# 256 small fp32 products of the identity on TensorE's 32x32 tiles, ahead of its first transposes, in a recommendation tower with pairwise products

### What is the reference?

```python
e = jnp.stack([tbl_0[ids[:, 0]], ..., tbl_25[ids[:, 25]]], axis=1)     # (2048, 26, 32)
x1 = jnp.einsum('bik,bjk,hij->bhk', e, e, W1) + b1[None, :, None]
x2 = jnp.einsum('bik,bjk,hij->bhk', x1, e, W2) + b2[None, :, None]
z = jnp.sum(jnp.concatenate([x1, x2], axis=1), axis=-1)                # (2048, 256)
h = jnp.concatenate([z, dense_ctx], axis=1)
h = jnp.maximum(h @ W_top1 + b_top1, 0.0)
h = jnp.maximum(h @ W_top2 + b_top2, 0.0)
return h @ W_top3
```

### Which lines change?

When the identity is ready, and before it waits for the dense features, TensorE multiplies 32x32 blocks of the identity with 52 of its columns: 16 rounds over the 16 pairs of a row tile q and a column tile a. The results go to PSUM banks 0 to 3, where nothing reads them; the kernel's own first products there start with `start=True`.

```diff
+WARM, WARM_COLUMNS = 16, 52
...
             eng.wait_ge(ident_ready, 1)
+
+            for n in range(WARM):
+                for a in range(Q):
+                    for q in range(Q):
+                        part = slice(K * q, K * q + K)
+                        nc.tensor.matmul(psum[K * a:K * a + K, q, 64 * (n % 8):64 * (n % 8) + WARM_COLUMNS], ident[part, 0:K],
+                                         ident[part, 0:WARM_COLUMNS], start=True, stop=True)
             eng.wait_ge(dense_ready, 1)
```

### What did one profiled run look like?

The page is one execution under the profiler, slowest core; times in us unless marked ns, Lnnn a source line. Parts: engine busy times, 40 slices in busy tenths (PEclk is TensorE's granted clock), DMA queues, the critical chain, the costliest instruction groups (busy, mean ns, idle before and its releaser), DMA issues.

```text
span 518.2 us, 13706 instructions
## 1 busy us (share of the span) xinstructions
PE 489.7 (94%) x5314; PEld 482.5 (93%) x5314; DVE 453.6 (88%) x1253; ACT 259.8 (50%) x528; POOL 363.2 (70%) x275
## 2 busy tenths in 40 slices
PE   2999889869799999999999999999999999999987
PEld 2898879859799999999999999999999999999987
DVE  6699979499899999899989999899989899989642
ACT  6777644465526463636344544545364636356401
POOL 5777977757786778767878788788888787850000
PEclk9899899979989999999999999999999999999999
DMA  6530021120111202020202020202012020000000
GB/s 201 164 111 14 9 58 34 36 52 18 41 32 23 51 13 57 13 60 10 57 12 59 10 57 10 50 20 46 19 16 53 11 58 10 9 11 2 1 0 3
DMA packets 14050, 19.58 MB, mean 38 GB/s; under 512 B 5171, under 2 KB 11576, under 8 KB 13886
## 3 DMA queue, kind: packets, MB, share of 16 engines
q0 software_dynamic: 8512, 4.38, 8.4%
q1 hardware_dynamic: 5502, 14.73, 8.0%
HBM read 19.08 MB, written 0.01 MB: 37 GB/s over the span
## 4 chain that ended last, share of the span: by engine, by line
PE 79%; DVE 13%; DMA 3%; issue 2%; SPq 2%; ACT 1%; POOL 0%; DVEq 0%; ACTq 0%; POOLq 0%
PE psum L885 35%; PE psum L907 17%; PE psum L926 12%; PE psum L949 4%; PE psum L971 4%; DVE work L651 4%; DVE onehot L477 3%; PE psum L901 3%; DMA onehot<-in_tbl 2%; PE psum L859 1%; PE psum L861 1%; DMA emb<-in_tbl,idx 1%; PE psum L944 1%; DVE embT L633 1%; DVE ids_left L472 1%
## 5 line engine op out<-in xcount | busy, mean ns | idle before, releaser
L388 POOL DMA_INDIRECT emb<-in_tbl,idx x266 | 360.4, 1355 | 100.7 <-issue 64.0
L885 PE MATMUL psum<-diag,work 128*109 128x108 f32 x2048 | 210.5, 263 | 8.8 <-DVE work L651 6.5
L885 PEld LDWEIGHTS psum<-diag,work 128*109 128x109 f32 x2048 | 204.5, 178 | 9.7 <-DVE work L651 7.2
L755 ACT COPY t_area<-psum 109x432 f32<-109x432 f32 x256 | 132.8, 520 | 124.0 <-PE psum L885 122.3
L651 DVE TENSOR_TENSOR work<-embT 128x32 f32<-128x32 f32 (+12 forms) x416 | 129.2, 387 | 0.0
L739 ACT COPY diag<-embT 32x416 f32<-32x416 f32 x128 | 69.9, 546 | 17.3 <-DVE embT L633 15.7
L907 PE MATMUL psum<-t_area,v 128*128 128x128 f32 x608 | 70.5, 275 | 0.0
L907 PEld LDWEIGHTS psum<-t_area,v 128*128 128x128 f32 x608 | 69.2, 192 | 0.0
L926 PE MATMUL psum<-table_parts,onehot 125*128 125x96 bf16 x1350 | 63.8, 208 | 4.5 <-DVE onehot L477 2.9
L926 PEld LDWEIGHTS psum<-table_parts,onehot 125*128 125x128 bf16 x1350 | 61.9, 99 | 5.3 <-DVE onehot L477 3.5
L477 DVE TENSOR_SCALAR onehot<-ids_left 125x1280 bf16<-125x1280 bf16 (+1 forms) x150 | 58.1, 459 | 0.5
(11 more groups left out here) (103 smaller groups left out, 460.2 us busy)
## 6 DMA issues: line engine op xcount, KB each, us to landing
ids_all<-in_short_ids SPq DMA_DIRECT2D x15, 625.0 KB
emb<-in_tbl,idx POOLq DMA_INDIRECT x266
t_area<-in_L_rec_W SPq DMA_DIRECT2D x1, 1664.0 KB
work<-in_W_top SPq DMA_DIRECT2D x2, 512.0 KB, 11.1
onehot<-in_tbl SPq DMA_DIRECT2D x5, 156.2 KB
onehot<-in_tbl SPq DMA_DIRECT2D x5, 125.0 KB
t_area<-in_L_rec_W SPq DMA_DIRECT2D x1, 338.0 KB, 3.6
idx<-in_ids SPq DMA_DIRECT2D x4, 52.0 KB, 1.9
```

Source lines behind the costliest of these rows:

```text
L388: eng.indirect_dma_start(emb[n][:, f * K:(f + 1) * K], None, tables[f], bass.IndirectOffsetOnAxis(ap=idx[:, t * F + f:t * F + f + 1], axis=0),
L755: nc.scalar.copy(dst, src).then_inc(t_out, 1)
L885: last = nc.tensor.matmul(dst[:, :, c * TS:(c + 1) * TS], pairs[:, half, g % HALF, c, :], diag[:, g, :, :], start=True, stop=True)
```

### How long did it take before?

| | us |
|---|---|
| median of 3 runs (lowest, highest) | 520.24 (519.96, 520.79) |
| profiled execution, its own time | 520.07 |
| its span | 518.2 |
| busy: PE / DVE / ACT / POOL | 489.7 / 453.6 / 259.8 / 363.2 |
| mean granted TensorE clock | 0.983 of full |

### What was expected?

The prediction took the chain of waits through VectorE, not TensorE, to bound the kernel where the change acts. It summed 520.2 + 0 gain + 0.1 for instruction loading to about 520.3 us, range 518.8 to 523.8 us.

### Faster or slower?

Change in run time: +1.4%.

| | us |
|---|---|
| before, median of 10 runs (lowest, highest) | 520.34 (517.94, 525.75) |
| after, median of 10 runs (lowest, highest) | 526.90 (525.38, 532.83) |
| ratio, with its 95% interval | 1.0141 (1.0099 to 1.0183) |
| profiled execution after, its own time | 526.05 |
| its span | 524.2 |

A forecast was written before the change was run, and what follows sets the result against it.

The forecast's parts named there:

- term of 0.1 us for loading them: Instruction loading for the added products: forecast to add 0.1 us to the 520.2 us of before.
- Where the change acts, TensorE does not set the end: Early part: chain of waits runs through VectorE from 25.85 us, back to TensorE only at 45.22 us.
- 2.08 us of slack: ScalarE's 13 copies end at 23.77 us, VectorE halves the diagonals at 25.85 us; 2.08 us to spare.
- nothing on the chain reads the dense transposes early: The dense transposes, 3.24 us on TensorE, would move later without delaying the chain of waits.
- What the products may bring goes into slack: W2's transposes from 13.02 us: full clock shrinks their 4.69 us by perhaps 1.3 us; gain at the end 0.
- The products take 5.7 to 11.4 us and end before W2 arrives: 256 products on TensorE from about 1.5 us, if the four row tiles overlap, end between 7 and 13 us.
- The small products overlap: Added products on TensorE: different tiles can work in parallel, per the Trainium skill; no row of before shows it.
- The strongest way to slower: Added products hardly overlap: at 70 ns each they end at 19.4 us, kernel about 523.3 us; slower overall given 0.31.

### Why was the prediction wrong?

**Main cause.** TensorE ran out of instructions; the failed step of the prediction is its term of 0.1 us for loading them. The change writes 256 products as 1,024 instructions in a straight line, and TensorE stood still 1.78 + 4.06 + 1.79 = 7.63 us between its bursts of 223, 128, 128 and 33 recorded matmuls (two for a product) while more were loaded. The trace names no wait in these holes; that they are a want of instructions is shown by what ends them: in the changed kernel, in the one with products of 4 columns and in the one with the big loads held back, each of the nine restarts came 1.2 to 1.5 us after a packet of 16,384 bytes had ended on the queue of instruction loads. With the holes, its products of W2 with W1 began at 23.47 instead of 17.55 us, and ScalarE filled the first tile's diagonals 5.07 us late; the kernel went from 520.34 to 526.90 us. The same 256 products written as a loop of 16 turns had only pauses of some 0.27 us at its turns, loaded no early packet, and took 521.13 us against 520.48 us of the kernel before, a ratio of 1.0017 (0.9979 to 1.0055).

**Where the change acts, TensorE does not set the end: wrong as a step.** The prediction read the chain of waits, found VectorE on it from 25.85 to 45.22 us, and took from this 2.08 us of slack at the first meeting of the engines (copies done at 23.77, used at 25.85 us). There was a narrower slack later: TensorE and ScalarE go on side by side with VectorE, and ScalarE reached its first fill of the diagonals only 0.87 us before VectorE's transposed embeddings. A branch that is not on the chain has the smallest of the slacks on its way to the end, and that one is read from the wait at the last meeting, not from the first. It bore 0.87 of 5.92 us. The 2.08 us themselves were read rightly: ScalarE's first 13 copies came 24.29 - 18.32 = 5.97 us later, and VectorE's halving of the diagonals 29.79 - 25.85 = 3.94 us. A smaller statement failed too: the prediction held that nothing on the chain reads the dense transposes early. VectorE stood 5.72 us for them and began to split the short tables 1.00 us late, at 21.04 us; its later wait of 3.16 us for the copies hid that here.

**What the products may bring goes into slack: right in its size and its place, not in its cause.** The transposes of W2 ran at a granted clock of 0.50 before, until 16.3 us, and at 1.00 after that. With the loop of products they ran at 1.00 and their stretch fell from 17.55 - 13.02 = 4.53 us to 17.11 - 14.04 = 3.07 us; 1.3 us had been estimated, 1.46 measured. The products did not raise the clock, though: after 9.07 us of them in the loop the dense transposes still started 213 to 214 ns apart, as W2's do at a granted 0.50, and the clock rose only at 14.24 us, at the end of the dense transposes. Before the change these had ended at 10.00 us, and the clock had fallen at 12.89 us, just ahead of W2's at 13.02; the products held the dense transposes back until W2's followed them without a pause. That the estimate was met is luck in this respect. With 64 products in place of 256 the products of W2 with W1 began 1.2 us earlier than before the change, and TensorE then waited 1.40 us for VectorE at 32.70 us; the kernel took 520.65 us, a ratio of 1.0000 (0.9965 to 1.0034). No gain that can be told came out at the end.

**The products take 5.7 to 11.4 us and end before W2 arrives: the failed term.** Busy time was within that, 7.58 us. What was mis-sized is the term for instruction loading, put at 0.1 us: it was 7.63 us of standing still, so the products ended at 16.7 and not by 13 us. With the holes taken away by subtraction alone the products of W2 with W1 would start at 23.47 - 7.63 = 15.84 us (an estimate), and in the loop they did start at 17.11 us; both are ahead of the 17.55 us of before. The Trainium skill, Advanced Engine Details and Errata, Sequencer Loop, names reading the next instruction as the sequencer's first step; the holes here are time at that step, by inference from the packets that end them and from the loop, since the trace shows no wait of its own for it.

**The small products overlap: right.** One product of 128 columns takes 0.22 us, which makes 0.09 us for 52 columns one by one at full clock; 64 of them would take 5.8 us, and took 1.81. With 4 columns instead of 52 a burst of 128 recorded matmuls took 1.88 to 1.92 instead of 1.95 to 2.15 us, so there columns hardly count; the first burst of 223 did get shorter, 2.18 instead of 2.97 us. The Trainium skill, TensorEngine Tiling (Array Packing), Instruction Overhead, says that a matmul of one column takes as long as one of 60; the middle bursts agree, the first one only in part.

**The strongest way to slower.** The prediction's rival, 523.3 us, had products that hardly overlap and last to 19.4 us. The kernel did become slower, by more than that, but by another mechanism: the products overlapped well, and TensorE ran out of instructions. That this rival pointed the right way is luck. Work of the products is excluded as the cause, as the loop had TensorE at the same products for 9.07 us, from 1.59 to 10.66 us, at no loss that can be told, and as products of 4 columns in a straight line still took 527.19 us, a ratio of 1.0109 (1.0051 to 1.0167).

**What stays open.** The span grew by 6.0 us and the delay at the first tile explains 5.07; the remainder comes up after the sixth of the 16 tiles and has no cause shown. One kernel's runs spread over 8 us (517.9 to 525.8 before), more than that. Open is also why 1.2 to 1.5 us pass between the end of an instruction packet and TensorE's restart.

### What carries over to other kernels?

Price added instructions by their number as well as by their work: instructions of some 7 ns each (7.58 us for 1,024) are used up faster here than they are loaded, so filler or tiny products belong in a loop, or in a number that fits in what the engine already holds (64 products did here). Where a change sits off the chain of waits, follow its branch to every later meeting with the chain and take the smallest wait there as slack, before calling it free. Do not take it for granted that small products raise the clock: look for the rise, which came here with the transposes behind them. And a higher clock pays only where TensorE sets the pace: 1.46 us won on the transposes here were worth nothing.

### What did the runs show of the hardware?

- TensorE ran 223 recorded matmuls with about as many weight loads, some 450 instructions, before its first hole, in each of the three straight lines of 256 products, and 256 instructions between two holes. An instruction packet has 16,384 bytes; over 256 instructions that is 64 bytes for one. Each restart came 1.2 to 1.5 us after a packet's end, in all nine holes.
- With the big loads held back (DMA share 0.16 from 5 to 13 us) the holes lasted 2.06, 1.56 and 1.57 us; the second one lasted 4.06 us while W2 and other inputs were being loaded (share 0.84), as its packet started 3.74 instead of 1.15 us after the restart before it.
- The small products did not raise TensorE's clock. In the loop it ran them from 1.59 to 10.66 us, and the dense transposes behind them still started 213 to 214 ns apart; the clock rose at 14.24 us, at the end of these transposes, and from there on W2's transposes, with as many columns, started 110 to 118 ns apart. The same two paces stand on either side of the rise in the changed kernel (20.96 us), with 64 products (12.67 us) and before the change (9.47 us), each time after the dense transposes had begun. Ahead of this first rise the trace has no record of the clock, and the 1.00 that the profile shows there is not the pace at which TensorE ran: 213 ns is also what W2's transposes take at a granted 0.50. Two stretches of the loop (us; PE busy and count, granted clock, DMA share, GB/s):

```profile
11.00:13.00 2.00, 2.00 (x12) 1.00 0.32 53
14.50:16.50 2.00, 2.00 (x20) 1.00 0.39 116
```

  With the big loads held back there was a pause again between the dense transposes, which ended at 17.31 us, and W2's, which began at 21.97 us: the clock fell at 20.06 us, and W2's took 5.44 us, although the same 256 products had run ahead.
- The load of the instructions seems to cost the data loads too. In the kernels with a straight line, even of 64 products, the dense features reached VectorE about 1.6 us later; VectorE began with them at 4.80 us before the change and at 4.83 us in the loop, but at 6.36 us in the changed kernel and at 6.45 us with 64 products. Its waits for them, before the change and with 64 products:

```profile
4.80 0.29 DVE L430 COPY v<-t_area 128x256 f32<-128x256 f32 x1 [1.49 <-DMA t_area<-in_dense_ctx]
```

```profile
6.45 0.29 DVE L433 COPY v<-t_area 128x256 f32<-128x256 f32 x1 [3.14 <-DMA t_area<-in_dense_ctx]
```

The load was issued at 2.55 to 2.56 us in all four. All four kernels with a straight line (256 products, 256 of 4 columns, 64, and 256 with the loads held back) have one instruction packet between 2 and 5 us, the loop and the kernel before none. No run isolates this, and with 64 products it came with no loss that can be told.
